# A hint of the jump back at the top of every loop turn, on all five engines

### What does this kernel compute?

```python
x = x + _L0_attn_a_ref(_layernorm(x), wq, wk, wv, wo)        # 32 heads of 16, rotary, causal
x = x + _L0_ffn_ref(_layernorm(x), U1, V1, U2, V2, b1, b2)   # low-rank gated feed-forward, 1376 wide
x = x + _L0_attn_b_ref(_layernorm(x), ...)                   # latent attention, 12 and 4 wide
x = x + _L0_ffn_ref(_layernorm(x), U1, V1, U2, V2, b1, b2)
x = x + _L1_attn_a_ref(_layernorm(x), ...)                   # state-space scan, 1024 channels x 16
x = x + _L1_ffn_ref(_layernorm(x), codes, absmax, bias)      # 4-bit weights, 512 x 512
x = x + _L1_attn_b_ref(_layernorm(x), Wq, Wkv, Wo, bo)       # grouped attention, 8 key heads
x = x + _L1_ffn_ref(_layernorm(x), codes, absmax, bias)
return x
```

### What was edited?

Every loop is opened through one helper, which asks for a hint on the branch that closes the loop. The hint is one extra instruction per engine, the first of each turn, that names the coming branch; the body is otherwise as it was. The turns written out behind the loops have none.

```diff
+        def turns(eng, n):
+
+            return nc.Fori(0, n, engines=[eng.engine], hint_back_edge=True)
...
-            with sp.Fori(0, B - 1) as b:
+            with turns(sp, B - 1) as b:
                 first_pass(sp, b, False)
...
-            with sp.Fori(0, B - 1) as b:
+            with turns(sp, B - 1) as b:
                 second_pass(sp, b, False)
...
-            with pool.Fori(0, B):
+            with turns(pool, B):
...
-            with pool.Fori(0, B - 1):
+            with turns(pool, B - 1):
                 second_pass_gpsimd(False)
...
-            with act.Fori(0, B):
+            with turns(act, B):
...
-            with act.Fori(0, B - 1):
+            with turns(act, B - 1):
                 second_pass_scalar(False)
...
-            with dve.Fori(0, B):
+            with turns(dve, B):
...
-            with dve.Fori(0, B - 1):
+            with turns(dve, B - 1):
                 second_pass_vector(False)
...
-            with pe.Fori(0, B):
+            with turns(pe, B):
...
-            with pe.Fori(0, B - 1):
+            with turns(pe, B - 1):
                 second_pass_tensor(False)
```

### Where does the old version spend its time?

One profiled execution on the slowest core, in us unless ns is written; L12 is line 12 of the kernel. 1 busy time (PEld: TensorE's weight loads), 2 busy tenths in 40 slices (PEclk: granted clock), 3 DMA queues, 4 the chain that ended last, 5 costly groups with the idle time before them and its releaser, 6 DMA issues.

```text
span 3766.8 us, 46029 instructions
## 1 busy us (share of the span) xinstructions
PE 3315.7 (88%) x17108; PEld 1674.9 (44%) x17152; DVE 2363.4 (63%) x3121; ACT 1655.7 (44%) x3015; POOL 996.1 (26%) x768
## 2 busy tenths in 40 slices
PE   0898898999988988999789899897898897998999
PEld 0452334664523346645224466452244654444544
DVE  7646548966465489664654797545547974463564
ACT  0343537633436276334362763343627633342523
POOL 5010006840100068401000684010015840101010
PEclk6898998998989989989899899899998998988999
DMA  4220001122200010222000112220001113112020
GB/s 136 80 73 10 1 1 35 34 75 86 72 10 1 1 35 34 74 87 72 10 1 1 35 34 73 87 72 10 1 1 35 34 44 83 34 48 79 10 60 13
DMA packets 138683, 158.13 MB, mean 42 GB/s; under 512 B 49886, under 2 KB 99802, under 8 KB 138330
## 3 DMA queue, kind: packets, MB, share of 16 engines
q1 hardware_dynamic: 138457, 155.09, 13.0%
HBM read 101.43 MB, written 11.27 MB: 30 GB/s over the span
## 4 chain that ended last, share of the span: by engine, by line
PE 69%; DVE 11%; ACT 8%; issue 6%; DMA 4%; SPq 2%; POOL 0%; ACTq 0%; DVEq 0%; another core or an unknown queue 0%; POOLq 0%
PE banks L652 7%; PE banks L635 6%; PE banks L603 6%; PE banks L1251 6%; PE banks L1317 5%; PE banks L1327 5%; PE banks L1115 4%; DVE row_max L708 4%; PE banks L956 3%; PE banks L810 3%; DMA arena<-in_wo 3%; PE banks L423 2%; ACT arena L771 2%; PE banks L1105 2%; PE banks L1164 2%
## 5 line engine op out<-in xcount | busy, mean ns | idle before, releaser
L771 ACT ACTIVATE arena<-banks 128x512 f32<-128x512 f32 (+1 forms) x1216 | 652.5, 576 | 573.0 <-PE banks L638 356.0
L708 DVE TENSOR_REDUCE row_max<-banks 128x1 f32<-128x384 f32 (+4 forms) x960 | 739.9, 793 | 238.0 <-PE banks L606 149.8
L402 POOL TENSOR_SCALAR ln_rstd<-ln_mean_var 128x1 f32<-128x1 f32 x112 | 42.4, 379 | 2119.1 <-DVE ln_mean_var L358 2119.1
L603 PE MATMUL banks<-arena 96*128 96x128 bf16 (+2 forms) x1504 | 474.4, 365 | 97.3 <-DVE arena L1012 39.8
L1478 POOL TENSOR_TENSOR arena<-arena 128x1024 f32<-128x1024 f32 x204 | 478.0, 2360 | 161.4 <-PE banks L1327 106.3
L635 PE MATMUL banks<-arena 128*128 128x512 bf16 (+4 forms) x1524 | 450.0, 335 | 39.2 <-ACT arena L771 21.2
L1436 ACT ACTIVATE banks<-arena,A 128x511 f32<-128x511 f32 x512 | 330.6, 679 | 72.4 <-DVE arena L1533 59.2
L652 PE MATMUL banks<-arena 128*32 128x512 f32 (+3 forms) x3072 | 326.5, 498 | 0.9
L603 PEld LDWEIGHTS banks<-arena 96*128 96x128 bf16 (+1 forms) x1536 | 146.7, 103 | 394.3 <-DVE row_max L708 217.5
L1317 PE MATMUL banks<-arena 128*128 128x128 f32 x2048 | 258.9, 280 | 47.2 <-ACT arena L1418 47.2
L433 ACT ACTIVATE xT<-banks 128x512 f32<-128x512 f32 x144 | 84.9, 597 | 476.0 <-PE banks L414 476.0
(11 more groups left out here) (202 smaller groups left out, 5027.6 us busy)
## 6 DMA issues: line engine op xcount, KB each, us to landing
arena<-arena SPq DMA_DIRECT2D x312, 128.0 KB
arena<-state_rows SPq DMA_DIRECT2D x48, 512.0 KB, 3.7
arena<-in_W_inT SPq DMA_DIRECT2D x8, 2048.0 KB, 11.9
arena<-in_W_outT SPq DMA_DIRECT2D x4, 2048.0 KB, 11.2
arena<-in_x SPq DMA_DIRECT2D x4, 1024.0 KB, 5.8
arena<-in_wq SPq DMA_DIRECT2D x4, 1024.0 KB, 5.4
arena<-in_wk SPq DMA_DIRECT2D x4, 1024.0 KB, 7.8
arena<-in_wv SPq DMA_DIRECT2D x4, 1024.0 KB, 9.9
```

The lines of the kernel that those rows point to most:

```text
L603: mm = pe.matmul(bank[:, at], a.q(GRP * hg + g)[0:a.rows[0]][:, qt * P:(qt + 1) * P], a.k(GRP * hg + g)[0:a.rows[0]][:, 0:tile.width], sta ...
L708: dve.tensor_reduce(m.mx[:, hg % 2, v:v + a.pair * tile.heads], scores, AX.X, ALU.max).then_inc(a.maxed, 1)
L771: act.activation(a.probs[:, i % SLOTS, tile.all()], m.bank[:, a.second_bank(i), tile.all()], ACT.Exp, scale=a.scale).then_inc(a.exped, 1)
```

### How long did it take before?

| | before |
|---|---|
| time, median of 3 (lowest to highest) | 3763.45 us (3762.32 to 3776.75) |
| the profiled execution's own time | 3768.61 us |
| its span | 3766.8 us |
| mean granted TensorE clock | 0.937 |
| PE busy | 3315.7 us (88%), 17108 matmuls |
| PEld busy | 1674.9 us (44%), 17152 weight loads |
| DVE busy | 2363.4 us (63%), 3121 instructions |
| ACT busy | 1655.7 us (44%), 3015 instructions |
| POOL busy | 996.1 us (26%), 768 instructions |
| chain that ended last | PE 69%, DVE 11%, ACT 8%, issue 6%, DMA 4%, SPq 2% |
| queues of kind "instruction" | 146 + 80 packets, 2.39 + 0.65 MB |

### Did it help?

About level: a run takes 0.47% less time than it did.

The changed kernel takes 3748.91 us, median of seven runs (3746.76 to 3753.11), against 3765.13 us for the kernel before in seven runs (3760.81 to 3776.75). The ratio is 0.9953, 95% interval 0.9944 to 0.9963: faster by 0.47%, 16 us by the medians. The profiled executions have spans of 3766.8 us before and 3747.1 us after, 19.7 us apart. A seam is the stretch between the last TensorE work of one turn and the first of the next. The five seams with a jump back give more than the whole of this difference, and about 3 us are given back elsewhere.

A forecast was written before the change was run, and what follows sets the result against it. The prediction took TensorE to set the pace at the seams between turns. Saving 18.3 us of idle and 15 us of slow clock, together 33 us, took 3763.45 us to about 3730; it predicted 3731 us, range 3721 to 3757 us.

The forecast's parts named there:

- The main cause: At TensorE's five jumps back, the sequencer lacks the loop top's instructions; the hint brings them in, leaving about 1.55 us per seam.
- the other engines' late instructions: Behind the jumps back, these were claimed hidden behind TensorE's first results before and after the change; no gain counted.
- The first term: TensorE's idle time at five seams with a jump falls from 26.1 us to 1.55 us each, taking off 18.3 us.
- the second term: Behind the five jumps, TensorE's work runs at full clock instead of 0.50, saving about 3 us per seam, 15 us.
- The strongest way to the other side: Hint too late for jumps; each of two loop exits gains 3.5 us idle and 3 us slow clock: about 3776 us.
- a shorter idle that still slows the clock: At TensorE's seams behind jumps, idle shrinks but the clock still falls: about 3745 us.
- the chance of 0.74: For the whole kernel, the predicted chance of being faster by over 0.5%.
- the one that had 0.22: For the whole kernel, the predicted outcome of a time within 0.5% of the kernel before.

### Why was the prediction right about the jump and too high in the gain?

**The main cause was right: TensorE waited at its own jumps for instructions that were not there.** A seam is the stretch between the last TensorE work of one turn and the first of the next. The kernel before spends 3.5 to 4.2 us in each of TensorE's five taken compare-and-branch instructions; with the hint at the top of the turn they take 0.34 to 0.38 us. Three kernels isolate it. With the hint in TensorE's loops alone the ratio is 0.9954, that of the full change being 0.9953; with the hint in the four other engines alone it is 0.9995 (0.9985 to 1.0005); with TensorE's hint moved to just before the jump it is 1.0001, and the branch takes 3.6 us again. Where the hint stands decides, then. How it works inside is open: it adds no packet to the 26 of 16 KB that TensorE's instruction queue shows in the first turn, and the one inside the branch is gone. The Trainium skill, in "Runtime: NRT & Kernel Launch", section "Instruction fetch mechanics", says that a taken branch to code outside the window held forces a fetch before execution goes on; this trace agrees, with a 16 KB instruction packet that starts at 855.4 us, inside the branch that runs from 854.5 to 858.1 us.

**Only TensorE's jumps count.** The prediction held that the other engines' late instructions hide behind TensorE's first results. Their hints alone indeed change nothing that can be measured. But there was little to hide: before the change their compare-and-branch took 0.04 to 0.07 us at every jump, and GpSimd was at its next instruction 0.2 us later.

**The first term, idle time, was a little too high.** It was to fall by 18.3 us, from 26.1 us at five seams to the 1.55 us of a seam without a jump. It fell by 16.5 us, as a hinted jump is not free: each seam costs 1.9 us, with 0.35 us in the branch against 0.08 us where it falls through. In "Advanced Engine Details and Errata", section "Control Flow Timing", the Trainium skill gives a compare-and-branch about 108 ns; here the branch that falls through took 76 to 88 ns, and the taken one three times the page's figure at best.

**The step that failed is the size of the second term, the clock.** This term is what TensorE would save by running at full clock behind the shorter waits. The forecast took the 6.00 us at a granted clock of 0.50 behind the first jump, counted 3 us of it as lost, and multiplied by five for 15 us. That window was the slowest of the five. By the mean clocks of 0.50, 0.53, 0.62, 0.64 and 0.66 there were only 12.3 us to be had. And the shorter idle of 1.9 us did not keep the clock up everywhere: behind the five jumps it is 0.52, 1.00, 1.00, 0.72 and 0.72 in the changed kernel, so 6.1 us came instead of 15. With TensorE's turns written out, so that it never jumps and is idle for 1.3 us at a seam, the clock is full behind all seven seams between turns; with the same stream held at each seam until it was idle for 2.4 to 3.3 us, it was down behind five. So no jump is needed for the clock to fall, and a shorter idle time makes a fall rarer. Its length alone does not decide: with the hint in TensorE's loops alone the clock was full behind the first jump after 1.97 us of idle, where the changed kernel had 0.52 after 1.95 us. What decides in between stays open.

**Some 3 us went back elsewhere, which the sum did not have.** 16.5 + 6.1 = 22.6 us at the seams became 19.7 us in the span and 16 us by the medians. The clock also falls inside the turns, and not at the same places in every turn. One such place, behind the same wait of 1.80 us, in the third turn before and then after (start us, us, instruction, count):

```profile
2019.60 0.66 PE L414 MATMUL banks<-ident,xn 128*128 128x128 f32 x4 [1.80 <-DVE xn L366]
2020.10 1.02 PE L1124 MATMUL banks<-V,arena 128*128 128x512 f32 x2
```

```profile
2012.39 0.67 PE L414 MATMUL banks<-ident,xn 128*128 128x128 f32 x4 [1.80 <-DVE xn L366]
2012.89 1.88 PE L1124 MATMUL banks<-V,arena 128*128 128x512 f32 x2
```

The windows of this place in the second, third and fourth turn, before:

```profile
1265.60:1269.00 3.40, 2.93 (x26) 1.00 0.00 0
2020.30:2023.70 3.40, 2.93 (x21) 1.00 0.00 0
2775.80:2779.20 3.40, 3.40 (x13) 0.51 0.00 0
```

After:

```profile
1262.00:1265.40 3.40, 3.40 (x12) 0.50 0.00 0
2012.90:2016.30 3.40, 3.40 (x13) 0.50 0.00 0
2763.90:2767.30 3.40, 3.40 (x12) 0.51 0.00 0
```

The fall stands in one turn before and in three after, so it is not new; two more of at most 3.4 x 0.5 = 1.7 us each would make up the 3 us. But that the change brought them isn't shown. Each kernel has one profiled execution, and TensorE's first turn, which lies ahead of every jump back, already differs by 1.2 us between the two (749.1 us before, 747.9 us after, without its seam).

**The strongest way to the other side did not happen in this kernel, but its gap exists.** The prediction's case for a slowdown was that the hint takes away instructions that are needed where a loop is left, so that each exit gains a gap like those of the jumps. In the changed kernel TensorE is idle at the two exits for 1.67 and 1.57 us, against 1.56 and 1.51 us before. With 32 more TensorE instructions at the end of each turn the exit of the first loop cost 3.5 us, and the second loop's jumps cost 3.6 to 3.7 us in spite of the hint.

The result of 3748.91 us lies inside the range of 3721 to 3757 us, 18 us above the forecast of 3731 us. It is nearer to the 3745 us that the prediction gave for a shorter idle that still slows the clock, and at three of the five jumps that is what happened. The move of 0.47% falls just short of the 0.5% that the chance of 0.74 was put on; the outcome is the one that had 0.22.

### What carries over to other kernels?

When the engine that sets the pace has a loop body of thousands of instructions, look up its compare-and-branch by the line of the loop: here the taken branches of 3.5 us and more fell to under 0.4 us with a hint at the top of the turn, while a hint right before the jump did nothing. The gain is that stall times the number of taken jumps on the critical engine; what the clock gives back is a bonus to be summed window by window, from every seam and not from the slowest. After any later edit of the loop look at the branch and at the exit again, since 32 instructions more a turn were enough to bring the stall back in one of the two loops.

### What did the runs show of the hardware that was not expected?

- A hint can be there and not work: 0.36 us for the taken jump of the second loop in one kernel and 3.63 to 3.68 us in another that differs by 32 TensorE instructions a turn. At the exit of the first loop the same kernel shows a gap of 3.48 us without a jump.
- Idle times of 1.9 us were followed by a lowered clock at some seams and by full clock at others: at 853.4 us a granted clock of 0.52 for 6 us, at 1608.1 and 2359.0 us 1.00. In the kernel with TensorE's hint alone the first of these seams, after 1.97 us, has 1.00.
- The hint did not show as a fetch of its own: 26 packets of 16 KB in the first turn with it and without it, and 143 against 146 in all.
- The jumps of the four other engines took 0.04 to 0.07 us without a hint, in the same kernel in which TensorE's took 3.5 to 4.2 us.
- The written-out stream of TensorE, which is several times as long, had the lowest cost: 1.3 us at a seam, and 137 packets of 16 KB on the instruction queue against 143 with the hint. None of its waits that the profile calls "issue" is over 0.2 us.
